# Where the product nb = -mean * rstd of a layer norm is made: one Pool operation or four ScalarE operations

**Trace summary.** The page is one execution under the profiler, slowest core; times in us unless marked ns, Lnnn a source line. Parts: engine busy times, 40 slices in busy tenths (PEclk is TensorE's granted clock), DMA queues, the critical chain, the costliest instruction groups (busy, mean ns, idle before and its releaser), DMA issues.

```text
span 683.1 us, 11919 instructions
## 1 busy us (share of the span) xinstructions
PE 615.9 (90%) x4270; PEld 537.1 (79%) x4270; DVE 453.3 (66%) x1069; ACT 371.1 (54%) x944; POOL 291.6 (43%) x286
## 2 busy tenths in 40 slices
PE   4898889998999999988878887988999999999997
PEld 4676767777777777777878787657888999999997
DVE  6889999899889988866756555455776333333334
ACT  2765766667677766356647887454665322222220
POOL 7866667677876666746654221121000011111110
PEclk9989999999999999999999999999999999999999
DMA  3900011001100000000002000254200699999973
GB/s 86 279 5 13 0 30 36 12 1 30 36 13 3 4 1 1 0 1 1 1 1 71 0 1 1 71 139 165 91 2 1 204 292 327 301 317 324 332 233 110
DMA packets 24498, 60.41 MB, mean 88 GB/s; under 512 B 5544, under 2 KB 13088, under 8 KB 24440
## 3 DMA queue, kind: packets, MB, share of 16 engines
q1 hardware_dynamic: 20048, 54.88, 24.8%
q0 software_dynamic: 4128, 4.57, 3.1%
q10 hardware_dynamic: 264, 0.20, 0.1%
HBM read 54.88 MB, written 1.57 MB: 83 GB/s over the span
## 4 chain that ended last, share of the span: by engine, by line
PE 41%; DVE 21%; ACT 15%; POOL 12%; issue 8%; DMA 1%; DVEq 0%; POOLq 0%; ACTq 0%
PE mm L1840 8%; PE op L1858 7%; DVE uc L826 5%; PE mm L1846 5%; PE mm L185 5%; ACT xn L416 4%; POOL nb L279 3%; DVE X L848 2%; POOL rs L277 2%; ACT uc L548 2%; ACT u L544 2%; PE op L1826 1%; DVE YN L1589 1%; PE op L185 1%; PE op L1828 1%
## 5 line engine op out<-in xcount | busy, mean ns | idle before, releaser
L1685 DVE SCALAR_TENSOR_TENSOR ac<-mm,b1b,gl 128x128 f32<-128x128 f32 x128 | 36.1, 345 | 90.0 <-ACT gl L1552 90.0
L826 DVE SCALAR_TENSOR_TENSOR uc<-u,pc,uc 128x512 f32<-128x512 f32 (+1 forms) x96 | 81.6, 864 | 21.0 <-ACT uc L548 18.7
L1455 POOL DMA_DIRECT2D oall<-osb x30 | 20.9, 696 | 174.9 <-DVE osb L1677 174.9
L1552 ACT ACTIVATE gl<-mm,b1b 128x128 f32<-128x128 f32 x128 | 36.6, 368 | 97.6 <-PE mm L1846 97.6
L416 ACT ACTIVATE xn<-X,nb,rs 128x192 f32<-128x192 f32 x80 | 37.2, 536 | 74.8 <-POOL nb L279 74.8
L185 PE MATMUL mm<-uchi,whi_z 128*128 128x512 f32 (+1 forms) x160 | 64.4, 403 | 4.3 <-ACT dec L601 4.3
L185 PE MATMUL mm<-uchi,wlo_z 128*128 128x512 f32 (+1 forms) x160 | 63.6, 398 | 0.0
L1840 PE MATMUL mm<-sl2T,w1b 128*128 128x128 f32 x512 | 62.5, 275 | 0.0
L1840 PEld LDWEIGHTS mm<-sl2T,w1b 128*128 128x128 f32 x512 | 61.2, 192 | 0.2
L1858 PE MATMUL op<-w2b,ac 128*128 128x192 f32 x256 | 50.2, 339 | 0.2 <-DVE ac L1685 0.2
L301 POOL TENSOR_TENSOR sglo<-sig,sghi 128x512 fp32r<-128x512 f32 x16 | 22.0, 1373 | 56.1 <-ACT sghi L571 56.0
(11 more groups left out here) (295 smaller groups left out, 1714.9 us busy)
## 6 DMA issues: line engine op xcount, KB each, us to landing
w1b<-w SPq DMA_DIRECT2D x32, 768.0 KB, 8.5
w2b<-w SPq DMA_DIRECT2D x32, 384.0 KB, 4.7
wsl<-wsl SPq DMA_DIRECT2D x8, 576.0 KB
b2b<-b SPq DMA_DIRECT2D x32, 96.0 KB, 6.8
oall<-osb POOLq DMA_DIRECT2D x30, 96.0 KB, 7.3
wst_z<-wz SPq DMA_DIRECT2D x4, 576.0 KB, 3.9
wst_u<-wu SPq DMA_DIRECT2D x4, 384.0 KB, 3.6
out<-X SPq DMA_DIRECT2D x8, 192.0 KB, 1.9
```

What stands on the lines that cost most here:

```text
L826: dv.scalar_tensor_tensor(out=o, in0=u[r, p, h, :, k:k + S], scalar=pc[r, l, h, W1 + k - 1:W1 + k], in1=o, op0=ALU.mult, op1=ALU.add).then ...
L1552: ac.activation(gl[:, n % 2, c, :], MM[2 * (n % 2) + 1][:, c * P:(c + 1) * P], ACT.Gelu_apprx_tanh, bias=b1b[:, k, HID // P + c:HID // P + ...
L1685: dv.scalar_tensor_tensor(out=ac2[:, n % 2, c, :], in0=MM[2 * (n % 2)][:, c * P:(c + 1) * P], scalar=b1b[:, k, c:c + 1], in1=gl[:, n % 2, ...
```

**Timings so far.**

| | us |
|---|---|
| median of 3 runs | 684.01 (683.05 to 684.18) |
| the profiled execution's own time | 684.82 |
| its span | 683.1 |
| busy: PE, DVE, ACT, Pool | 615.9, 453.3, 371.1, 291.6 |
| granted TensorE clock, mean | 0.99 of full speed |
| share of Pool's nb (L279) and rs (L277) in the chain that ended last | 3%, 2% |
| share of ACT's xn (L416) in that chain | 4% |
| ACT idle before xn until Pool's nb | 74.8 in 17 waits |
| one nb on Pool, shortest / median / longest | 0.200 / 1.889 / 2.158 |
| nb on Pool, first and last start | 15.8, 306.8 |

**Task.**

```python
def _layernorm(x, g, b):
    m = jnp.mean(x, axis=-1, keepdims=True)
    v = jnp.mean(jnp.square(x - m), axis=-1, keepdims=True)
    return (x - m) * jax.lax.rsqrt(v + EPS) * g + b

def _block(x, ...):
    h = _layernorm(x, g, bt)
    uv = h @ Wi.T + bi
    u, v = (uv[..., :D], uv[..., D:])
    uc = _dwconv_causal(u, cw, cb)
    delta = jax.nn.softplus(uc @ wd.T + bd_)
    Bm = uc @ wB.T + bB_
    Cm = uc @ wC.T + bC_
    y = _selective_scan(uc, delta, Bm, Cm)
    y = y * jax.nn.sigmoid(v)
    return x + (y @ wo.T + bo)
```

**Modification.** Pool's product nb is taken out of `pool_rs`. ScalarE makes each of the four columns of nb in `act_ln` by an Identity activation of the column of nm, scaled by the column of rs, waits for the four, and goes on to xn. The semaphore pl_nb now counts these four operations; who waited only for Pool's own progress waits for pl_rs instead.

```diff
@@ -270,13 +270,11 @@
                 if j >= 2:
                     pl.wait_ge(s["ac_xn"], TPC * (j - 1))
                 if j >= 1:
-                    pl.wait_ge(s["pl_nb"], j)
+                    pl.wait_ge(s["pl_nb"], TPC * j)
                 pl.tensor_scalar(ve[:], mv[:, :, 1], EPS, None, ALU.add).then_inc(s["pl_ch"], 1)
                 pl.wait_ge(s["pl_ch"], j + 2)
                 pl.tensor_scalar(nm[:], mv[:, :, 0], -1.0, None, ALU.mult).then_inc(s["pl_rs"], 1)
                 pl.tensor_tensor(rs[:, j % 2, :], ve[:], mhalf[:, 0:TPC], ALU.pow).then_inc(s["pl_rs"], 1)
-                pl.wait_ge(s["pl_rs"], 2 * j + 2)
-                pl.tensor_tensor(nb[:, j % 2, :], nm[:], rs[:, j % 2, :], ALU.mult).then_inc(s["pl_nb"], 1)
 
             gather(0)
             gather(1)
@@ -312,7 +310,7 @@
                 pl.tensor_tensor(lo, uc[:, p, 0, :], hi[:, 0, :].bitcast(F32), ALU.subtract).then_inc(s["dv_uclo"], 1)
                 if i >= 2:
                     pool_rs(i + 2)
-                    pl.wait_ge(s["pl_nb"], i + 3)
+                    pl.wait_ge(s["pl_rs"], 2 * (i + 3))
                 pl.wait_ge(s["dv_uclo"], 2 * i + 1)
                 pl.tensor_tensor(hi[DB:P, 1, :], uc[0:DB, p, 1, :], hi[0:DB, 1, :].bitcast(F32), ALU.subtract).then_inc(s["dv_uclo"], 1)
                 pl.wait_ge(s["dv_uclo"], 2 * i + 2)
@@ -344,7 +342,7 @@
                                      pattern=[[MN, NS // MN]], channel_multiplier=-1).then_inc(s["pl_f"], 1)
                 if i == 1:
                     pool_rs(3)
-                    pl.wait_ge(s["pl_nb"], 4)
+                    pl.wait_ge(s["pl_rs"], 8)
                     low_conv(1)
                     low_gate(1)
                     add_bout(0)
@@ -359,7 +357,7 @@
 
                 f, e = fg[:, a % 2, :, 1:], eqk[:, a % 2]
                 if a < 2:
-                    pl.wait_ge(s["pl_nb"], STEPS + 3 + a)
+                    pl.wait_ge(s["pl_rs"], 2 * (STEPS + 3 + a))
                 else:
                     pl.wait_ge(s["pl_rs2"], a - 1)
                 for k, n in enumerate((0, 1, 2) if a % 2 == 0 else (1, 2, 0)):
@@ -409,9 +407,12 @@
         def act_ln(ac, j):
 
             c = j % NC
-            ac.wait_ge(s["pl_nb"], j + 1)
+            ac.wait_ge(s["pl_rs"], 2 * j + 2)
             if j >= 2:
                 ac.wait_ge(s["pe_t"], 2 * (j - 1))
+            for t in range(TPC):
+                ac.activation(nb[:, j % 2, t:t + 1], nm[:, t:t + 1], ACT.Identity, bias=0.0, scale=rs[:, j % 2, t:t + 1]).then_inc(s["pl_nb"], 1)
+            ac.wait_ge(s["pl_nb"], TPC * (j + 1))
             for t in range(TPC):
                 ac.activation(xn[:, j % 2, t, :], X[:, TPC * c + t, :], ACT.Identity,
                               bias=nb[:, j % 2, t:t + 1], scale=rs[:, j % 2, t:t + 1]).then_inc(s["ac_xn"], 1)
@@ -625,7 +626,7 @@
             for t in range(TPC):
                 dv.wait_ge(s["dv_st"], TPC * j + t + 1)
                 if j >= 1:
-                    dv.wait_ge(s["pl_nb"], j)
+                    dv.wait_ge(s["pl_nb"], TPC * j)
                 dv.bn_aggr(mv[:, t, :], st[:, t, :]).then_inc(s["dv_mv"], 1)
 
         def dve_hlo(dv, j):
```

**Forecast.** One ring was taken to set each tower step: DVE's statistics, Pool's ve, nm, rs, nb, ScalarE's xn, u, uc, DVE's taps. 684.0 - 9.8 - 1.0 + 2.4 gave about 676 us, range 669 to 681.5.

**Effect.** Change in run time: +1.7%.

The change makes the kernel slower: 696.09 us (median of 4 runs, 695.48 to 697.27) beside 684.1 us of the kernel before in the same session. The ratio is 1.0171, with a 95% interval of 1.0147 to 1.0195, so about 12 us are lost. The profiled execution has a span of 693.7 us, where it was 683.1.

The account below looks back on a forecast made before the run.

Parts of the forecast that it names:

- DVE waits 1.25 us for uc, so it can take up this gain: Tower step, DVE before its taps: its 1.25 us wait lets the earlier xn count, about 15 steps at 0.65 us, 9.8 us.
- Pool's product held by the scan: Tower step, Pool's nb: its four columns take 1.90 us, held until DVE's scan ends; 0.2 us at shortest without a scan.
- The four one-column operations: ScalarE before xn: one column about 0.37 us, four about 1.2 us with overlap, so xn starts 0.7 us earlier.
- The loss in the first chunks: Second and third chunk, where xn runs on ScalarE's own chain with nb long ready: 1.2 us each, 2.4 us lost.
- Nothing for Pool's next product: Pool's product on uchi, after nb in the tower step: should still be held by the scan, so no gain counted.
- About 1 us more from one step near the tower's end: The step at 289 us: about 1 us gained on top of the 9.8 us from about 15 steps.
- The way named for the other side: ScalarE's one-column operations do not overlap and take nb's 2.0 us; only 2.4 us lost remains, 686.4 us; slower 0.07.

**Why the prediction was wrong.**

I forecast 676 us, from 669 to 681.5, and 696.1 us was measured: the change loses 12 us instead of gaining 8.

- **The main cause.** Pool's sglo, a subtraction of 128x512 from two SBUF inputs, comes 1.1 us earlier, because it follows ScalarE's xn at the same distance (8.11 us from start to start in the matching step of both kernels). It now starts 0.36 us before VectorE's last tap and holds it: 1.67 us instead of 0.74, in a step that grew from 15.82 to 16.75 us. Nine steps of the tower lost 0.92 to 0.95 us so, and two more, in which VectorE also makes the weight part wlo_u, lost 2.03 us each, as sglo held the fifth tap (1.81 us) and the Pool subtraction behind it, sghi, the sixth (1.66 us). With only a wait of sglo for the six taps added, the changed kernel took 681.5 us, which takes away all of the loss and 2 us more. The same wait in the kernel before gives 680.5 us, so about 3 us of that belong to the wait.
- **The step that failed: "DVE waits 1.25 us for uc, so it can take up this gain".** I read the idle time before the taps as room. It went, to 0.15 us, but the first tap then ran into Pool's addition of bout to X and took 2.09 us, ending 6.64 us after the scan's start, exactly as before. With that addition cut to one column in both kernels, the change gained 8.9 us (665.5 beside 674.4). That this is close to the 8 us forecast is partly luck: a step won 0.88 us there, where I had counted 0.65. The gain was real, and two Pool operations undid it: the addition, which stayed, took it away, and sglo, which moved, made a loss of it.
- **Pool's product held by the scan: right.** I had read it from an end at 232.77 beside the scan's 232.78. With the product put back on Pool beside ScalarE's four operations it again took 1.90 us while the scan ran, and the kernel took 693.1 us. I had thus seen that a VectorE operation holds a Pool operation, and did not ask where a Pool operation would hold one of VectorE's. The Trainium skill says it in "SBUF — State Buffer", section "SBUF: two separate sides": the port pair shared by VectorE and GpSimd is an exclusive lock, held for the whole instruction, and a VectorE operation with two SBUF inputs takes it against a GpSimd operation that reads SBUF. The trace agrees: the first tap ends 0.55 us after Pool's addition and the last one 0.55 us after sglo.
- **The four one-column operations: right in kind, too dear.** I counted 1.2 us; they took 0.85 us, 284 ns each. The Trainium skill, "ScalarE: Activation LUTs", section "What ACT_TABLE_LOAD costs", has about 280 ns for a very short activation with one pointer operand, and an overlap of about 93 ns between neighbours; the trace agrees, with 284 ns and 0.85 us for four. xn came 1.1 us earlier, not 0.7. The cost of the four operations is not the loss: when xn was held back to the end of the scan, the kernel with the four operations took 683.0 us, the same as before.
- **The loss in the first chunks: about right.** I counted 2.4 us; the first step's addition to X came 2.05 us later, of which up to 0.5 us is the gather of the embeddings, which landed later in that run (3.90 us where it took 3.44).
- **Nothing for Pool's next product: nearly right.** Pool's next subtraction, uchi, stayed held by the scan, but came out 0.3 us sooner. In the steps with wlo_u this put Pool's addition of bout ahead of VectorE's two operations, which then took 2.77 us instead of 1.13. With the product put back on Pool they took 1.13 us again, and two such steps took 16.98 us instead of 18.25. For the whole kernel the medians then lie 3.0 us lower (693.1 beside 696.1) and the ratio 1 us, and its intervals (1.0116 to 1.0197 beside 1.0147 to 1.0195) do not tell this from none. Where xn was held back, the same order on Pool cost nothing (683.0 us).
- **About 1 us more from one step near the tower's end: about right.** That step went from 17.38 to 16.03 us, and the two ahead of it were shorter by 0.57 and 1.11 us. These 3.0 us take the largest lag, 15.1 us, down to 12.1.
- **The way named for the other side** (operations on ScalarE that do not overlap, 686.4 us) was not the one that came. It looked for the danger in what was added, and the danger lay in what followed sooner.

Left open: how the lag went from 12.0 us at the attention's first xn to 10.6 us at the end. TensorE's granted clock was 0.985 in the mean, where it was 0.99 before. It did not make the steps longer: two neighbouring steps of the changed kernel took 16.74 and 16.75 us at a mean granted clock of 0.90 and 1.00.

**What to carry to other kernels.**

When an operation comes off the critical path, list what starts sooner by it on every engine, and lay these new starts against the operations of the engines with which they share a port. A gap on VectorE ahead of an operation with two SBUF inputs is room only if no Pool operation with SBUF inputs lies in it. Where ScalarE's progress sets off Pool work beside VectorE's SBUF work, a wait that lets VectorE finish first can be worth more than the earlier start.

**What the runs showed of the hardware.**

- Of a Pool operation and a VectorE operation that both read two inputs from SBUF, the one that is held ends nearly its own time after the end of the other, 0.1 to 0.2 us less in these steps: a tap of 0.74 us ended 0.55 us after Pool's operation. Pool's addition of bout takes 1.82 us when alone. It took 2.64 us when VectorE's wlo_z, which started 0.21 us later, ran to 248.18 (247.44 + 0.74); it ended 1.69 us after that, and wlo_z took the same 0.74 us as in the kernel before. So a start 0.21 us ahead, as the trace has it, did not give Pool the port there.
- In the step with wlo_u a start of the same 0.21 us ahead did give it to Pool, and VectorE waited 1.6 us. The two differ in kind: wlo_z is a plain subtraction, and wlo_u also takes a scalar for each row from SBUF. Whether this decides it was not tried; the starts in the trace alone do not tell at this distance who wins.
- An operation of VectorE with one input in PSUM is not held: hlo (from tp in PSUM and hhi in SBUF) took 0.67 us from 255.06 on, while Pool's sghi was running (254.67 to 256.29, of which the last tap held it up to 255.14), and its mean over 20 is 0.68 us. The Trainium skill, "GPSIMD Engine Reference", section "1. Specifications", names as contending the VectorE instructions in a two-port mode or with two SBUF inputs; this agrees.
